# Coefficient stores over three tiles, and the last stage's first loads issued inside the stage before it

### What does this kernel compute?

```python
def _L0_conv_ref(x, w1):
    ...
    x_ht = dht_2d(x)
    out_ht = jnp.zeros((B, Cout, H, W), dtype=x.dtype)
    out_ht = out_ht.at[:, :, :M1, :M2].set(compl_mul2d(x_ht[:, :, :M1, :M2], w1))
    y = dht_2d(out_ht) / (H * W)
    y = gaussian_smoothing_4d(y)
    ...
    return y * mask
...
def _L1_conv_ref(x, w_in, b_in, fft_filter, w_dw, b_dw, w_out, b_out):
    ...
    x = lax.conv_general_dilated(x, w_in, (1, 1), 'SAME', dimension_numbers=DN)
    x = x + b_in[None, :, None, None]
    xp = x.reshape(B, C, H // P, P, W // P, P).transpose(0, 1, 2, 4, 3, 5)
    xf = jnp.fft.rfft2(xp)
    xf = xf * fft_filter
    xp = jnp.fft.irfft2(xf, s=(P, P))
    ...
    x = lax.conv_general_dilated(x, w_dw, (1, 1), 'SAME', dimension_numbers=DN, feature_group_count=C)
    x = x + b_dw[None, :, None, None]
    x = jax.nn.gelu(x, approximate=False)
    x = lax.conv_general_dilated(x, w_out, (1, 1), 'SAME', dimension_numbers=DN)
    return x + b_out[None, :, None, None]
```

### Which lines change?

The store tiles become three, taken in turn over the 40 stores (`store_of`). The sums over v (`half_sum`) have one tile instead of two, and at the start of the stage the banks of step 0 are finished before those of step 1 begin. The tiles of the last stage's loads (three of `xs`, two of `op`) now lie in the memory of `whole`, which holds the smoothed modes until the last group of batches has been read. SyncE issues the first three loads of coefficients and the first two of operators after the stores of steps 16, 17 and 18, and no longer waits for the stores at the end of the stage. In `conv`, SyncE issues the third load of operators and the small loads for the mean (GpSimd issued those before) and then waits for all stores; VectorE waits for them ahead of its first transpose. The mean's input lies in `zs1` instead of `zt`. The first shifted copies no longer wait for the zeroing.

```diff
-        with nc.sbuf_tensor("win_t", [128, C], F32) as win_t, nc.sbuf_tensor("bias_f", [128, C], F32) as bias_f, \
-                nc.sbuf_tensor("padded", [128, KC, (B + 2 * R) * CI], F32) as whole:
-            padded = whole[0:KP]
+        whole = sb("whole", [128, KC * (B + 2 * R) * CI])
+        xs = [whole[:, k * UNIT_X:(k + 1) * UNIT_X].rearrange("p (b g c n) -> p b g c n", b=2, g=NG, c=CU) for k in range(3)]
+        op = [whole[:, 3 * UNIT_X + k * UNIT_OP:3 * UNIT_X + (k + 1) * UNIT_OP].rearrange("p (s c o) -> p s c o", s=2, c=CU) for k in range(2)]
+        xs_in = [keep.enter_context(nc.semaphore(f"xs_in{k}")) for k in range(3)]
+        stored = [keep.enter_context(nc.semaphore(f"coef_stored{n}")) for n in range(3)]
+
+        with nc.sbuf_tensor("win_t", [128, C], F32) as win_t, nc.sbuf_tensor("bias_f", [128, C], F32) as bias_f:
...
-            return [first_bank(j, m) for j in range(2) for m in range(first_banks(j))] + \
-                [second_bank(0, m) for m in range(second_banks(0))]
+            return [first_bank(0, m) for m in range(first_banks(0))] + [second_bank(0, m) for m in range(second_banks(0))] + \
+                [first_bank(1, m) for m in range(first_banks(1))]
...
+        half_sum = sb("half_sum", [128, GS * P, 4 * CI])
...
-        st = [sb(f"coef_st{n}", [128, 2, C, GS, NJ]) for n in range(2)]
+        tiles = [sb(f"coef_st{n}", [128, 2, C, GS, NJ]) for n in range(3)]
...
+        def store_of(k, pair):
+
+            n = 2 * k + pair
+            return tiles[n % 3], stored[n % 3], 16 * (n // 3)
...
-                    sp.dma_start(coef_d[first:first + 2, g].rearrange("b p n -> p b n"),
-                                 st[pair][:].rearrange("p b c s j -> p b (c s j)")).then_inc(stored[pair], 16)
-            for pair in range(2):
-                sp.wait_ge(stored[pair], 16 * STEPS)
+                    st, done, _ = store_of(k, pair)
+                    sp.dma_start(coef_d[first:first + 2, g].rearrange("b p n -> p b n"), st[:].rearrange("p b c s j -> p b (c s j)")).then_inc(done, 16)
+                if k >= STEPS - 4 and k < STEPS - 1:
+                    n = k - (STEPS - 4)
+                    sp.wait_ge(smoothed, (2 * R + 1) * QUADS)
+                    for q in range(3):
+                        sp.wait_ge(stored[q], 16 * len(range(q, 2 * NG, 3)))
+                    load_coefs(sp, coef_d, xs[n], xs_in[n], n)
+                    if n < 2:
+                        load_op(sp, op_d, op[n], xs_in[n], n)
...
+def load_coefs(sp, coef_d, xs, xs_in, n):
+
+    i, unit = n // (C // CU), n % (C // CU)
+    sp.dma_start(xs.rearrange("p b g c n -> p b g (c n)"),
+                 coef_d[2 * i:2 * i + 2, :, :, unit * GS * CU * NJ:(unit + 1) * GS * CU * NJ].rearrange("b g p n -> p b g n")).then_inc(xs_in, 16)
+
+
+def load_op(sp, op_d, op, xs_in, n):
+
+    unit = n % (C // CU)
+    sp.dma_start(op.rearrange("p s c o -> p s (c o)"),
+                 op_d[:, :, unit * CU:(unit + 1) * CU].rearrange("p s c o -> p s (c o)")).then_inc(xs_in, 16)
...
-            for n in range(XR - 1):
-                load(n)
+            load_op(sp, op_d, op[2], xs_in[2], 2)
+            for h in range(CH):
+                for role in range(2):
+                    for side in range(2):
+                        sp.dma_start(flat[:, h, role, side], dc_d[role, side, h * 128:(h + 1) * 128]).then_inc(flat_in, 16)
+            with nc.allow_non_contiguous_dma(reason="256 words, once"):
+                sp.dma_start(bin_col[:], a["b_in"].rearrange("(h c) -> c h", h=CH)).then_inc(flat_in, 16)
+            for q in range(3):
+                sp.wait_ge(stored[q], ALL_STORES[q])
...
+            shift(nc.scalar.copy, act, 0, True)
             act.wait_ge(zero_set, 2 * SR + 4)
-            shift(nc.scalar.copy, act, 0, True)
...
             dve.wait_ge(mid_step, 4 * CH + 2)
+            for q in range(3):
+                dve.wait_ge(stored[q], ALL_STORES[q])
             run(0, True)
...
-            for h in range(CH):
-                for role in range(2):
-                    for side in range(2):
-                        pool.dma_start(flat[:, h, role, side], dc_d[role, side, h * 128:(h + 1) * 128]).then_inc(flat_in, 16)
-            with nc.allow_non_contiguous_dma(reason="256 words, once"):
-                pool.dma_start(bin_col[:], a["b_in"].rearrange("(h c) -> c h", h=CH)).then_inc(flat_in, 16)
-            pool.wait_ge(zero_set, 2 * SR + 4)
```

More of the change, by code:

```diff
@@ L50 @@
 NFAST = 96
+UNIT_X, UNIT_OP = 2 * NG * CU * GS * NJ, 2 * CU * PF
 MID0, MID1 = 44, 92
@@ L171, in build @@
         bout = sb("bout", [128, 1])
-        with nc.sbuf_tensor("win_t", [128, C], F32) as win_t, nc.sbuf_tensor("bias_f", [128, C], F32) as bias_f, \
-                nc.sbuf_tensor("padded", [128, KC, (B + 2 * R) * CI], F32) as whole:
-            padded = whole[0:KP]
+        whole = sb("whole", [128, KC * (B + 2 * R) * CI])
[4 more added lines that the diff above has]
+        with nc.sbuf_tensor("win_t", [128, C], F32) as win_t, nc.sbuf_tensor("bias_f", [128, C], F32) as bias_f:
+            padded = whole[0:KP, 0:KC * (B + 2 * R) * CI].rearrange("p (k n) -> p k n", k=KC)
             with nc.sbuf_tensor("region", [128, C * PF + PF * 128], F32) as region, ExitStack() as ctx:
-                space = whole[:].rearrange("p k n -> p (k n)")
+                space = whole[:]
                 xin = [(space, region[:, C * PF:])[n >= 3][:, 2048 * (n % 3 if n < 3 else n - 3):][:, 0:2048].rearrange("p (g n) -> p g n", g=8)
@@ L189, in build @@
                     smooth(nc, pair, sm_c, smc_in, smc_zero, padded)
-            coefs(nc, a, gauss, padded, win_t, bias_f, coef_d)
-        conv(nc, a, op_d, dc_d, coef_d, wout_t, wout_at, bdw, bdw_all, bout, out)
+            coefs(nc, a, gauss, padded, win_t, bias_f, coef_d, stored, op_d, xs, op, xs_in)
+        conv(nc, a, op_d, dc_d, coef_d, stored, xs, op, xs_in, wout_t, wout_at, bdw, bdw_all, bout, out)
 def operators(nc, a, op_d, dc_d, region, xin, x_in, op0_stored, win_t, wout_t, wout_at, bias_f, bdw, bdw_all, bout):
@@ L663, in _, with coefs @@
             dve.wait_ge(padding, 2)
-def coefs(nc, a, gauss, padded, win_t, bias_f, coef_d):
+def coefs(nc, a, gauss, padded, win_t, bias_f, coef_d, stored, op_d, xs, op, xs_in):
     QUADS = B // 4
@@ L737, in coefs @@
         now = [sb(f"now{n}", [KP, KC, 4 * CI]) for n in range(2)]
-        half_sum = [sb(f"half_sum{n}", [128, GS * P, 4 * CI]) for n in range(2)]
+        half_sum = sb("half_sum", [128, GS * P, 4 * CI])
         y = [sb(f"y{n}", [128, 2, GS, 2 * NJ, P, P]) for n in range(2)]
         y_edge = sb("y_edge", [128, 2, 2 * NJ, P, P])
-        st = [sb(f"coef_st{n}", [128, 2, C, GS, NJ]) for n in range(2)]
+        tiles = [sb(f"coef_st{n}", [128, 2, C, GS, NJ]) for n in range(3)]
         ab_ps = [ctx.enter_context(nc.psum_tensor(f"ab_ps{i}", [128, 512], F32)) for i in range(AB)]
@@ L747, in coefs @@
         biased, const_set, edge_zero = sem("biased"), sem("const_set"), sem("edge_zero")
-        stored = [sem(f"coef_stored{n}") for n in range(2)]
         bias = bias_f[:].unsqueeze(2)
+        def store_of(k, pair):
+            n = 2 * k + pair
+            return tiles[n % 3], stored[n % 3], 16 * (n // 3)
         block = ctx.enter_context(nc.Block())
@@ L790, in fill @@
                         for i in range(1 if edge(step) else 4):
-                            mm = nc.tensor.matmul(ab_ps[at % AB][:, i * H:(i + 1) * H], half_sum[step % 2][:, 4 * w4 + i, 128 * pair:128 * (pair + 1)],
+                            mm = nc.tensor.matmul(ab_ps[at % AB][:, i * H:(i + 1) * H], half_sum[:, 4 * w4 + i, 128 * pair:128 * (pair + 1)],
                                                   rows_sb[:], start=True, stop=True)
@@ L824, in keep @@
                     if kind == "a" and edge(step):
-                        dst, src = half_sum[step % 2][:, 0, :], src[:, 0:4 * CI]
+                        dst, src = half_sum[:, 0, :], src[:, 0:4 * CI]
                     elif kind == "a":
-                        dst = half_sum[step % 2][:, 2 * m:2 * m + 2, :].rearrange("p w n -> p (w n)")
+                        dst = half_sum[:, 2 * m:2 * m + 2, :].rearrange("p w n -> p (w n)")
                     elif edge(step):
@@ L846, in _ @@
                     keep(k, n)
-                    if k >= 1 and s == 0:
-                        act.wait_ge(stored[pair], 16 * k)
+                    st, done, free = store_of(k, pair)
+                    if free and s == 0:
+                        act.wait_ge(done, free)
                     for jp in range(3):
@@ L851, in _ @@
                         act.wait_ge(c_done, r + 1)
-                        nc.scalar.copy(st[pair][:, 1, :, s, 2 * jp:2 * jp + 2],
+                        nc.scalar.copy(st[:, 1, :, s, 2 * jp:2 * jp + 2],
                                        c_ps[r % CR][1][:].rearrange("p j c -> p c j")).then_inc(c_kept_act, 1)
@@ L876, in _ @@
```

(42 more changed lines are left out.)

### Where does the old version spend its time?

One profiled execution on the slowest core, in us unless ns is written; L12 is line 12 of the kernel. 1 busy time (PEld: TensorE's weight loads), 2 busy tenths in 40 slices (PEclk: granted clock), 3 DMA queues, 4 the chain that ended last, 5 costly groups with the idle time before them and its releaser, 6 DMA issues.

```text
span 2703.4 us, 76919 instructions
## 1 busy us (share of the span) xinstructions
PE 2535.5 (94%) x33012; PEld 1949.3 (72%) x33012; DVE 1398.6 (52%) x1845; ACT 1505.3 (56%) x3156; POOL 671.6 (25%) x714
## 2 busy tenths in 40 slices
PE   8987688799999986999999999999999999999997
PEld 6422238677777776887888888888888888888885
DVE  7244255456564542555555555555555555555555
ACT  0400003455555545776766776676767676676673
POOL 0000002144544443223222222222222222222220
PEclk9999895899999998999999999999999999999998
DMA  4489970187787788657867757867866867866864
GB/s 102 188 308 311 247 247 0 43 346 327 327 344 328 316 362 290 195 182 231 264 184 242 258 183 231 266 191 226 270 188 225 267 189 225 269 193 213 282 193 180
DMA packets 496597, 637.45 MB, mean 236 GB/s; under 512 B 13687, under 2 KB 407650, under 8 KB 477410
## 3 DMA queue, kind: packets, MB, share of 16 engines
q1 hardware_dynamic: 487598, 570.45, 63.4%
q0 software_dynamic: 8672, 62.20, 6.1%
HBM read 380.68 MB, written 251.92 MB: 234 GB/s over the span
## 4 chain that ended last, share of the span: by engine, by line
PE 60%; DVE 0%; DMA 0%; issue 0%; ACT 0%; DVEq 0%; POOL 0%; SPq 0%; ACTq 0%; POOLq 0%
PE z_ps L1036 33%; PE z_ps L1038 15%; PE out_ps L1015 13%; DMA op<-op_scratch 0%; DVE zt L1124 0%; DVE image L1143 0%; ACT zs L1092 0%; POOL xsh L1071 0%; PE out_ps L1051 0%; DVEq L935 0%; ACT mid L1101 0%; SPq L978 0%; ACTq L935 0%; DVE mid_out L1168 0%; DVEq L1123 0%
## 5 line engine op out<-in xcount | busy, mean ns | idle before, releaser
L1036 PE MATMUL z_ps<-xsh,op 128*64 128x180 f32 x8192 | 1304.5, 317 | 24.7 <-POOL xsh L1071 24.1
L1036 PEld LDWEIGHTS z_ps<-xsh,op 128*64 128x64 f32 x8192 | 1094.7, 136 | 207.4 <-issue 159.6
L1038 PE MATMUL z_ps<-xs,op 128*64 128x160 f32 x8192 | 1233.3, 309 | 0.0
L1092 ACT ACTIVATE zs<-z_ps,bdw_all 128x198 f32<-128x198 f32 x2048 | 771.4, 439 | 467.2 <-PE z_ps L1038 373.3
L1038 PEld LDWEIGHTS z_ps<-xs,op 128*64 128x64 f32 x8192 | 903.4, 135 | 0.0
L1071 POOL COPY xsh<-xs 64x640 f32<-64x640 f32 x512 | 367.5, 719 | 1209.4 <-PE z_ps L1038 765.0
L1143 DVE TENSOR_TENSOR image<-out_ps,image 128x704 f32<-128x704 f32 x376 | 292.5, 820 | 553.8 <-PE out_ps L1015 553.8
L1124 DVE STREAM_TRANSPOSE zt<-zs 128x704 f32<-128x704 f32 x576 | 487.7, 886 | 42.0 <-issue 26.0
L1069 ACT COPY xsh<-xs 64x640 f32<-64x640 f32 x512 | 371.2, 725 | 42.9 <-DMA op<-op_scratch 30.7
L1015 PE MATMUL out_ps<-zt,wout_at 32*64 32x352 f32 x8064 | 365.1, 469 | 6.4 <-DVE image L1143 3.8
L883 DVE TENSOR_TENSOR coef_st<-c_ps,bias_f 128x512 f32<-128x512 f32 x360 | 232.7, 687 | 246.5 <-PE c_ps L812 200.7
(11 more groups left out here) (98 smaller groups left out, 1289.6 us busy)
## 6 DMA issues: line engine op xcount, KB each, us to landing
coef_scratch<-coef_st SPq DMA_DIRECT2D x40, 4096.0 KB, 13.2
xs<-coef_scratch SPq DMA_DIRECT2D x256, 640.0 KB, 4.9
op<-op_scratch SPq DMA_DIRECT2D x256, 512.0 KB, 5.9
out<-image POOLq DMA_DIRECT2D x56, 1024.0 KB, 7.7
region<-in_x SPq DMA_DIRECT2D x36, 1024.0 KB, 12.1
padded<-in_x SPq DMA_DIRECT2D x28, 1024.0 KB, 11.8
op_scratch<-region SPq DMA_DIRECT2D x16, 512.0 KB, 11.3
out<-image SPq DMA_DIRECT2D x8, 1024.0 KB, 7.5
```

The costliest lines, as they stand in the source:

```text
L1036: nc.tensor.matmul(tile[0:PF, :, ts, :], op[k][:, side, at, :], xsh[unit % SR][:, :, :, c].rearrange("p b g s j -> p b g (s j)"), start=si ...
L1038: mm = nc.tensor.matmul(tile[PF:128, :, ts, 0:NJ], op[k][:, side, at, :], xs[k][:, :, :, at], start=side == 0, stop=side == 1, skip_group_ ...
L1092: nc.scalar.activation(zs[u // (UNITS // 2)][:, (u * CB + c) % 32 // 2, :, c % 2], z_ps[bank % 4][:, c % 2 * NCOL:(c % 2 + 1) * NCOL], ACT ...
```

### What were the times without the change?

| | before |
|---|---|
| median of three runs | 2703.58 us (2699.26 to 2705.63) |
| the profiled execution, its time | 2705.18 us |
| its span | 2703.4 us |
| TensorE matmul busy | 2535.5 us (94%) |
| VectorE / ScalarE / GpSimd busy | 1398.6 / 1505.3 / 671.6 us |
| `coef_scratch<-coef_st`, 40 stores of 4096 KB | 13.2 us from issue to landing (median) |
| `xs<-coef_scratch`, 256 loads of 640 KB | 4.9 us from issue to landing (median) |
| `op<-op_scratch`, 256 loads of 512 KB | 5.9 us from issue to landing (median) |

### Faster or slower?

Change in run time: -0.61%.

| | before | after |
|---|---|---|
| median | 2703.44 us (2699.26 to 2707.81, 6 runs) | 2687.57 us (2682.04 to 2693.19, 6 runs) |
| ratio, 95% interval | | 0.9939 (0.9921 to 0.9957) |
| span of the profiled execution | 2703.4 us | 2688.6 us |

What follows compares the result with a forecast made beforehand. The prediction took TensorE to bound the coefficient stage, and stores filling the DMA engines its last 50 us. Gains of 5 (tile), 9 (seam) and 1 (clock) summed to 15 us: 2689 us, range 2677 to 2697.

Steps and rivals of the forecast that it cites:

- 5 us from the tile: Coefficient stage before its last 50 us: a third store tile removes the small holes, some 5 us.
- 9 from the seam: Passage from `coefs` to `conv`: first matmuls start soon after 1022 us, a second, shorter hole follows; gain about 9 us, not 16.
- 1 from the clock: Granted clock, 0.58 in the hole at the seam, has less time to fall: about 1 us, a guess.
- the last store will not land much earlier: Last 50 us of the coefficient stage: stores fill the DMA engines at share 0.89, 374 GB/s; TensorE only runs ahead.
- at most 20 us of idle time can go: Coefficient stage: TensorE is the limit, busy 471 of 491 us, so at most 20 us of idle time can go.
- the price of the early loads: Loads put among the stores: about 3.4 MB, 8 us at about 420 GB/s, mostly filling DMA gaps.
- The order of events: Seam: first units run out of input; the mean's loads arrive near 1034 us, the fourth unit starts near 1039 or 1040.
- The way to a slower end: Early loads and mean's loads delay stores, fourth unit and fourth load, tiles never held the stage: about 2711 us; slower 0.03.

### Why was the prediction right, and where its terms were not?

The main cause first: the third store tile, with which VectorE no longer stops for a store to land in most of the coefficient stage (`coefs`). With three tiles, but with the first loads of `conv` and the wait for all stores where they were before, the kernel took 2688.5 us; the whole change took 2687.6 and the kernel before 2703.4 (2703.6 in the rounds of the experiments). With two tiles and the rest of the change it took 2699.9. So the tile is worth 15 us by itself and 12 us on top of the rest. The early loads and the dropped wait, worth about 4 us alone, add 1 us to the tile, which is within the scatter. All of these but the kernel before also have the single tile for the sums over v and the new order of the first banks; with two store tiles TensorE's waits in the stage are still 18.4 us (18.1 before), so it is not these two that remove them.

**The forecast time (2689 us) and its sign were right, but the time by luck: terms that were off made up for each other.** I had 5 us from the tile, 9 from the seam (the passage from `coefs` to `conv`) and 1 from the clock. Measured from the first `c_ps` matmul, the profile after shows 15.2 us at the last one and still 15.2 us at the end: 15 from the stage and nothing from the seam.

**The first step that failed: the size of the tile's term.** I had the third tile remove small holes before the last 50 us of the stage, "some 5 us", and change little in the last 50 us, where the DMA engines were full already. The last `c_ps` matmul on `y_edge` (the input of the short third step of every five) stands where those 50 us begin. Its line before, after, and with three tiles alone (the second time of the range is its start):

```profile
L812 PE MATMUL c_ps<-win_t,y_edge x256: 376/376/480, 580.3 to 967.8; 64*128 64x256 f32 x128
```

```profile
L829 PE MATMUL c_ps<-win_t,y_edge x256: 376/376/480, 577.2 to 957.1; 64*128 64x256 f32 x128
```

```profile
L823 PE MATMUL c_ps<-win_t,y_edge x256: 376/376/480, 577.4 to 957.2; 64*128 64x256 f32 x128
```

From the first `c_ps` matmul (525.8, 526.2 and 526.6 us) these are 442.0, 430.9 and 430.6 us. So 11 us were won ahead of the last 50, where I had 5. Up to that matmul (526 to 968.2 us before, to 957.5 after), first the `c_ps` matmuls on `y` before the change (count, busy us and mean ns, idle us before them) and VectorE's waits for a landed store (total, times, longest), then the same matmuls after the change:

```profile
L812 PE MATMUL c_ps<-win_t,y 64*128 64x256 f32 x1792 | 201.9, 383 | 7.2 <-DVE coef_st L883 7.2
DVE coef_st L883 <- DMA coef_scratch<-coef_st: 20.1, 7, 7.9
```

```profile
L829 PE MATMUL c_ps<-win_t,y 64*128 64x256 f32 x1792 | 197.2, 378 | 0.0
```

After the change no engine waits for a landed store in this part. TensorE's waits of 7.2 us are gone, and the same 1792 matmuls are busy 4.7 us less. I had counted waits alone. Before the change TensorE is busy 8.1 of the 10 us from 910 to 920 us, and the granted clock is 0.92 of full there and 0.91 in the next 10 us; after, it is 1.00 in both. That the holes and the slower matmuls belong together is how I read it; no run here separates them. A hole would then cost more than its length.

**The second: "the last store will not land much earlier".** I read a DMA share of 0.89 over 50 us as full. With three tiles alone it was 1.00:

```profile
967.00:1017.00 50.00, 27.86 (x241) 24.21 (x238) 25.10 (x39) 14.06 (x23) 23.03 (x8) 0.81 1.00 424
```

There the first load that waits for all stores goes out at 492.8 us from the first `c_ps` matmul, and at 507.7 before: 14.9 us sooner, of which 11.4 were won ahead of the last 50 us and 3.5 in them. TensorE's own last `c_ps` matmul came 21.1 us sooner. In the whole change, with the early loads among the stores, the stores have landed 8.3 us sooner and the last `c_ps` matmul comes 15.2 us sooner, 4.1 of these from the last 50 us.

The tile does not work by closing the gap that the DMA engines have just ahead of the full stretch. Windows of 10 us (busy times, then clock, DMA share, GB/s), first of the kernel before:

```profile
960.00:970.00 10.00, 10.00 (x101) 8.40 (x97) 6.54 (x10) 5.55 (x9) 5.40 (x3) 1.00 0.46 192
970.00:980.00 10.00, 8.44 (x74) 7.69 (x72) 0.00 (x0) 4.10 (x7) 4.01 (x2) 1.00 0.99 416
```

then with three tiles alone:

```profile
950.00:960.00 10.00, 10.00 (x97) 8.57 (x87) 6.54 (x10) 5.62 (x10) 5.96 (x3) 1.00 0.46 192
960.00:970.00 10.00, 10.00 (x91) 9.39 (x91) 3.30 (x6) 5.96 (x11) 4.83 (x3) 1.00 0.99 416
```

and of the kernel after:

```profile
950.00:960.00 10.00, 10.00 (x94) 8.65 (x87) 6.54 (x10) 5.61 (x10) 6.06 (x3) 1.00 0.91 310
960.00:970.00 10.00, 10.00 (x92) 9.36 (x91) 3.38 (x6) 5.96 (x11) 4.81 (x3) 1.00 1.01 416
```

With the tile alone the gap is the same (0.46, 192 GB/s), 10 us sooner; only the early loads fill it (0.91). What differs is the window behind it: with two tiles VectorE does nothing from 970 to 980 us, as it waits for a store to land, and TensorE is busy for 8.4 of 10 us; with three it works, and TensorE is busy throughout.

**The idle time was not the whole bound either.** I wrote that at most 20 us of idle time can go. With three tiles alone the stage was 21.1 us shorter: 16.1 us of waits went (18.1 to 2.0), and the busy time of all 2048 `c_ps` matmuls on `y` fell by 5.5 us (232.5 to 227.0).

**The third: the seam's 9 us, and in it the price of the early loads.** The order of events was right. I had the first units start early, run out of input, and the fourth unit (4 channels of 2 batches) wait for the input of the small mean that GpSimd computes, behind the last stores. That is what the trace shows: a second hole of 13.1 us, ended by GpSimd's copy of the fourth unit, which stands behind its wait for `bin_col`, the last of the mean's loads. With the mean moved behind the sixth unit the kernel took 2681.1 us, 6.5 less, so this wait is shown to be a price. What failed is "mostly fill DMA gaps", with which the early loads cost nothing in my sum. Measured against three tiles alone, the stage with them ends 5.9 us later (475.7 against 469.8 us from its first `c_ps` matmul), with a wait of TensorE of 6.5 us, not 2.0. From there to the copy of the fourth unit it is 8.0 us less (29.8 against 37.8), which is near my 9; 2.1 us are left at that copy, 1.1 at the first transpose and 0.8 at the end. With two tiles it is the same picture: the stage ends 3.6 us later than before the change, and the way to the fourth unit is 7.1 us shorter. I had also counted 3.4 MB among the stores; it is 2.9 MB (three loads of 640 KB and two of 512 KB), as the third load of operators goes out behind the last store. Three windows of the kernel after:

```profile
1010.00:1020.00 10.00, 9.53 (x96) 8.64 (x96) 0.00 (x0) 7.59 (x16) 0.00 (x0) 0.79 1.01 431
1020.00:1032.00 12.00, 0.00 (x0) 0.00 (x0) 0.00 (x0) 1.06 (x3) 2.68 (x11) 0.68 0.81 272
1032.00:1040.00 8.00, 7.36 (x64) 6.82 (x66) 0.00 (x0) 2.97 (x7) 2.42 (x4) 0.62 0.09 24
```

TensorE starts on three units at a mean of 0.79 of full clock, stands, and starts again at 0.62 (0.5 is the lower level, 1.2 GHz). Before, it started once and then ran on, so that the fourth unit's copy held nobody. I had 1 us won for the clock; with the hole split in two there are two slow starts, and I count nothing won. What the clock took of the little that the seam had won isn't shown.

**The way to a slower end did not come about.** I had said that the early loads might delay stores, fourth unit and fourth load together, with tiles that never held the stage. The delay is real (3.6 us with two tiles, 5.9 with three) but smaller than what the shorter holes at the seam return (24.1 to 14.8 us with two tiles, 30.0 to 20.8 with three), and the tiles did hold the stage.

### What carries over to other kernels?

A mean share below 1 does not say that two buffers are enough. Up to 968 us the DMA engines of the kernel before had a mean share of 0.77, and still VectorE waited seven times, 20.1 us in all, for a store to land; with a third tile not once. To size such a change, follow one piece of work that both kernels do and compare its position: here 11 us were won where the waits of the limiting engine showed 7.2, the rest being the same matmuls at less busy time. Windows at equal times compare different work once one kernel is 10 us ahead.

Input loaded early takes its DMA time from what is stored there. Before a barrier is moved, list everything that the next stage needs in its first units, the small and late things too, and see that all are in front of the last bulk stores; here nine loads of 257 KB together and then one of 512 KB held TensorE in turn.

### What did the runs show of the hardware?

SyncE's issue of a load can take long behind stores of its own queue. In the kernel after, behind the last 4 MB stores, the issue of the eight loads of 32 KB for the mean took 16.8 us, and single ones up to 4.8 us:

```profile
1006.73 2.43 SPq L1023 DMA_DIRECT2D zs<-dc_scratch  x2
...
1014.75 8.30 SPq L1023 DMA_DIRECT2D zs<-dc_scratch  x2
1019.62 3.91 SPq L1023 DMA_DIRECT2D zs<-dc_scratch  x2
```

With these loads given to GpSimd, it issued the same eight in 4.35 us while the DMA engines were as full, and they took 9.1 us from issue to landing (median), against 15.1 us from SyncE. But they don't escape the engines: the load of `bin_col` (1 KB) took 13.4 us in GpSimd's queue, and 6.2 us in the kernel before, where no store was under way. The Trainium skill says the same in DMA: Bandwidth & Descriptors, section "Issuing engines are not separate DMA queues": transfers started by any engine run on the same 16 DMA engines and interleave. The traces agree on both counts, the interleaving (9.1 us, with 4 MB stores still under way in the other queue) and the shared engines (13.4 us).

A stream of 4 MB stores ran at 424 GB/s with the share at 1.00 in the kernel with three tiles and the loads and the wait as before the change (967 to 1017 us, the window shown above). So one store takes 4194304 B / 424 GB/s = 9.9 us of all engines (an estimate from that row).
